# Keys of the second sequence's second group formed by seven half-size products

**Trace summary.** How to read it: one execution, slowest core, us unless ns; L and a number is a source line. 1 busy time by engine, 2 the same in 40 slices (tenths; PEclk the granted TensorE clock), 3 DMA queues, 4 the chain that set the end, 5 groups by cost and what they waited for, 6 DMA issues and landing times.

```text
span 1581.7 us, 21742 instructions; the slowest of 8 cores (1573.9 to 1581.7 us)
## 1 busy us (share of the span) xinstructions
PE 1533.3 (97%) x7360; PEld 711.7 (45%) x7360; DVE 823.1 (52%) x1602; ACT 436.8 (28%) x814; POOL 347.2 (22%) x285
## 2 busy tenths in 40 slices
PE   7998999999999999999999999999999999999994
PEld 3443444444444444445444444444444454444441
DVE  4636654211434656566776664322325566656566
ACT  4534453222211112122433344212211221122121
POOL 0214820520110101011331850350020101101021
PEclk9999999999999999999999999999999999999997
DMA  8888988113353444435897679412152433445341
GB/s 237 228 218 249 266 226 227 54 45 103 113 123 60 94 108 97 94 89 132 180 228 206 167 181 241 130 54 83 64 172 53 115 82 84 110 96 102 84 106 53
DMA packets 226557, 211.66 MB, mean 134 GB/s; under 512 B 176528, under 2 KB 176528, under 8 KB 226448
## 3 DMA queue, kind: packets, MB, share of 16 engines
q1 hardware_dynamic: 198112, 133.19, 35.7%
q10 hardware_dynamic: 19264, 44.05, 9.0%
q0 software_dynamic: 9072, 33.03, 6.8%
HBM read 122.16 MB, written 45.09 MB: 106 GB/s over the span
## 4 chain that ended last, share of the span: by engine, by line
PE 79%; DVE 8%; DMA 4%; issue 3%; ACT 3%; SPq 1%; POOL 1%; DVEq 0%; ACTq 0%; POOLq 0%
PE ps L861 7%; PE ps L859 7%; PE ps L860 7%; PE ps L840 6%; PE ps L844 6%; PE ps L842 6%; PE ps L894 6%; PE ps L881 5%; PE ps L880 5%; PE ps L882 5%; PE ps L819 5%; PE ps L818 5%; PE ps L820 5%; DMA qt<-qn 2%; SPq L500 1%
## 5 line engine op out<-in xcount | busy, mean ns | idle before, releaser
L859 PE MATMUL ps<-kg,qb 128*128 128x512 bf16 (+3 forms) x640 | 219.2, 347 | 0.0
L860 PE MATMUL ps<-kg,qb 128*128 128x512 bf16 (+3 forms) x640 | 219.2, 347 | 0.0
L861 PE MATMUL ps<-kg,qb 128*128 128x512 bf16 (+3 forms) x640 | 218.9, 347 | 0.0
L765 POOL TENSOR_TENSOR yy<-xc,yy 128x1024 f32<-128x1024 f32 x31 | 72.8, 2348 | 649.0 <-ACT yy L1071 649.0
L880 PE MATMUL ps<-v,pt 128*128 128x512 bf16 x544 | 206.2, 379 | 0.0
L881 PE MATMUL ps<-v,pt 128*128 128x512 bf16 x544 | 206.2, 379 | 0.0
L882 PE MATMUL ps<-v,pt 128*128 128x512 bf16 x544 | 206.2, 379 | 0.0
L894 PE MATMUL ps<-wfb,qt 128*128 128x512 bf16 x512 | 120.2, 389 | 23.8 <-DMA qt<-qn 23.3
L950 ACT ACTIVATE stc<-stc,c 128x1 f32<-128x1 f32 x96 | 28.2, 294 | 392.2 <-DVE stc L1307 207.9
L1218 DVE TENSOR_TENSOR kg<-ps,kg 128x512 bf16<-128x512 f32 x64 | 43.8, 688 | 139.1 <-ACT kg L1000 139.0
L1049 ACT ACTIVATE row<-row,stc 128x1024 f32<-128x1024 f32 (+7 forms) x48 | 43.1, 898 | 243.7 <-DVE stc L1285 243.7
(11 more groups left out here) (181 smaller groups left out, 2738.1 us busy)
## 6 DMA issues: line engine op xcount, KB each, us to landing
ring<-wv_s ACTq DMA_DIRECT2D x56, 512.0 KB, 4.7
qb<-q_s SPq DMA_DIRECT2D x32, 512.0 KB, 4.8
xc<-x POOLq DMA_DIRECT2D x31, 512.0 KB, 5.0
out<-yy POOLq DMA_DIRECT2D x31, 512.0 KB, 5.6
ring<-h_s ACTq DMA_DIRECT2D x28, 512.0 KB, 4.5
xin<-x SPq DMA_DIRECT2D x24, 512.0 KB, 5.5
wv_s<-vso SPq DMA_DIRECT2D x4, 1792.0 KB, 11.2
q_s<-ko SPq DMA_DIRECT2D x12, 512.0 KB, 4.8
```

The costliest lines, as they stand in the source:

```text
L859: T.matmul(ps[:, 0:w], qh, kh, start=(j == 0), stop=False)
L860: T.matmul(ps[:, 0:w], qh, kl, start=False, stop=False)
L861: t = T.matmul(ps[:, 0:w], ql, kh, start=False, stop=(j == EC - 1 and k + 1 < len(ws)))
```

**Old kernel.**

| what | value |
|---|---|
| time, median of 3 runs | 1579.72 us (1578.06 to 1581.03) |
| the profiled execution: its time, its span on the slowest core | 1582.73 us, 1581.7 us |
| spans of the eight cores | 1573.9 to 1581.7 us |
| TensorE busy (share of the span) | 1533.3 us (97%) |
| VectorE, ScalarE, GpSimd busy | 823.1, 436.8, 347.2 us |
| chain that ended last, by engine | PE 79%, DVE 8%, DMA 4%, issue 3%, ACT 3% |
| mean DMA rate | 134 GB/s |

**Task.**

```python
def attn(x, WQ, WK, WV):                       # 16 x 2048 x 1024
    q, k, v = x @ WQ.T, x @ WK.T, x @ WV.T
    scores = q @ k.T * 1024 ** -0.5            # causal
    return softmax(mask(scores)) @ v
x = x + layernorm(attn(layernorm(x)))
x = x + layernorm(ffn(layernorm(x)))           # rms norm, 8-bit rounding, one product, bias
```

**Patch.** For the second sequence's second group the 16 direct key units (384 matmuls) are replaced by the same seven products as the values have, with 28 units of 12 matmuls (336). Their results pass through ScalarE and VectorE as those of the value products do. The products read S1 to S4 of H, which GpSimd makes during attention of the first sequence: eight rounds, one in each of the tiles 2 to 9, each with two loads, ten instructions ahead of the tile's addition, and one store. The input sums of that group, made under the direct key units before, are made under the value products of the first group (twelve) and under the key products (four). All product units, of the values too, use other PSUM banks than before: 4 to 7 and 0 to 3 in place of 2 to 5 and 0, 1, 6, 7.

```diff
+    def k_out(G, name, r):
+
+        t = kg[:, r + 4 * int(name[1] == "2"), 2 * G + int(name[2] == "2")]
+        return t, t.rearrange("p a c -> p (a c)").bitcast(F32)
+
+    def by_products(s, G):
+
+        return s > 0 and G == 1
...
+    SUMS_V = {(2 + i // 4, i % 4): i for i in range(4)}
+    SUMS_V.update({(4, 2): 4, (4, 3): 5, (5, 0): 6, (5, 1): 7, (6, 0): 8, (6, 1): 9, (6, 2): 10,
+                   (6, 3): 11})
+    SUMS_K = {(0, 2): 12, (0, 3): 13, (1, 1): 14, (1, 3): 15}
+
     def sums_at(G, w):
         return [w] if G else SUMS_AT.get(w, [])
+
+    phases = [(kind, s, G) for s in range(NSEQ) for G in range(2) for kind in ("K", "V")
+              if kind == "V" or by_products(s, G)]
...
-        elif key[0] == "V":
-            b = ((2, 3, 4, 5), (0, 1, 6, 7))[PROD[key[3]][2]][key[4]]
+        elif key[0] in ("V", "K"):
+            b = ((4, 5, 6, 7), (0, 1, 2, 3))[PROD[key[3]][2]][key[4]]
             last["kg"] = 3
...
+        elif PROD[k][0] in S_NAMES:
+            eng.wait_ge(hw_out, 16 * N_HW)
+            src = hss_d[S_NAMES.index(PROD[k][0]), 2 * r:2 * r + 2].rearrange("j p c -> p j c")
         else:
-            wait_full(eng, "KG", s, G, 1 if G else a, b)
-
-    def load_item(eng, n):
-        if items[n][0] == "KG":
-            out, src = ring[n % 4], h_d[items[n][4]]
-        else:
-            _, _, _, k, r = items[n]
-            out = ring[n % 4].rearrange("p (j c) -> p j c", j=2)
-            src = wvs_d[W_OPS.index(PROD[k][0]), 2 * r:2 * r + 2].rearrange("j p c -> p j c")
+            i, f = int(PROD[k][0][1]) - 1, int(PROD[k][0][2]) - 1
+            src = h_d[4 * i + 2 * r:4 * i + 2 * r + 2, :, f * E:f * E + E].rearrange(
+                "j p c -> p j c")
...
+        def weight_load(n):
+
+            r, q = n // 2, n % 2
+            if n == 0:
+                wait_full(GP, "AV", 0, 3, 1)
+                GP.wait_ge(hs_out[0], 16)
+                GP.wait_ge(hs_out[1], 16)
+            else:
+                GP.wait_ge(hw_out, 16 * n)
+            for i in range(2):
+                GP.dma_start(out=hw[:, 2 * i:2 * i + 2],
+                             in_=h_d[4 * i + r].rearrange("p (k a c) -> p k a c", k=2, a=2)
+                             [:, :, :, q * 256:q * 256 + 256]).then_inc(hw_in, 16)
+
+        def weight_sums(n):
+
+            r, q = n // 2, n % 2
+            GP.wait_ge(hw_in, 32 * (n + 1))
+            a11, a12, a21, a22 = [hw[:, i] for i in range(4)]
+            s1, s2, s3, s4 = [hs[:, i] for i in range(4)]
+            then(GP.tensor_tensor(hs[:, 2:4], a21, a22, ALU.add))
+            then(GP.tensor_tensor(s1, s3, s4, ALU.add))
+            then(GP.tensor_tensor(hs[:, 2:4], a11, a21, ALU.subtract))
+            GP.tensor_tensor(s2, s1, a11[:, 0], ALU.subtract)
+            then(GP.tensor_tensor(s3, s3, s4, ALU.add))
+            then(GP.tensor_tensor(s2, s2, a11[:, 1], ALU.subtract))
+            then(GP.tensor_tensor(s4, a12[:, 0], s2, ALU.subtract))
+            then(GP.tensor_tensor(s4, s4, a12[:, 1], ALU.add))
+            then(GP.tensor_copy(hw[:, :, 0], hs))
+            then(GP.tensor_tensor(hw[:, :, 1], hs, hw[:, :, 0], ALU.subtract))
+            GP.dma_start(out=hss_d[:, r, :, q * 512:q * 512 + 512].rearrange("o p c -> p o c"),
+                         in_=hw.rearrange("p o a c -> p o (a c)")).then_inc(hw_out, 16)
+
...
+                if s == 0 and NSEQ > 1 and 2 <= i < N_HW + 2:
+                    weight_sums(i - 2)
...
+                if s == 0 and NSEQ > 1 and i >= 1:
+                    if i < N_HW + 1:
+                        weight_load(i - 1)
...
+        def key_product(s, g, k):
+            _, b, _, starts, _, _ = PROD[k]
+            for r in range(4):
+                key = ("K", s, g, k, r)
+                ps = PS[bank[key]]
+                if r == 0 and b in T_NAMES:
+                    T.wait_ge(v_tl, sums_before(s, g) + 12 + T_NAMES.index(b) + 1)
+                if r == 0 and k == 0:
+                    for c in range(4):
+                        wait_lt(T, s, 8 + 2 * c)
+                if r % 2 == 0:
+                    wait_item(T, item["K", s, g, k, r // 2])
+                wait_empty(T, *key)
+                wt = ring[item["K", s, g, k, r // 2] % 4][:, r % 2 * E:r % 2 * E + E]
+                if PROD[k][0] in S_NAMES:
+                    wt = wt.rearrange("p (q a f c) -> p a q f c", q=2, a=2, f=2)
+                    blocks = [[wt[:, a, j // 2, j % 2] for j in range(4)] for a in range(2)]
+                else:
+                    wt = wt.rearrange("p (a f c) -> p a f c", a=2, f=4)
+                    blocks = [[wt[:, a, j] for j in range(4)] for a in range(2)]
+                for j in range(4):
+                    hi, lo = blocks[0][j], blocks[1][j]
+                    T.matmul(ps, hi, b_cols(g, b, 0, j), start=(starts and j == 0), stop=False,
+                             skip_group_check=not starts)
+                    T.matmul(ps, hi, b_cols(g, b, 1, j), start=False, stop=False,
+                             skip_group_check=not starts)
+                    t = T.matmul(ps, lo, b_cols(g, b, 0, j), start=False, stop=(j == 3),
+                                 skip_group_check=not starts)
+                t.then_inc(full[bank[key]], 1)
+
...
+                if by_products(s, g):
+                    for k in range(7):
+                        key_product(s, g, k)
+                else:
+                    for h, e in kg_units(g)[N_TAIL if s and not g else 0:]:
+                        keys(s, g, h, e)
                 for k in range(7):
                     value(s, g, k)
-            for h, e in kg_units(1):
-                wait_free(T, "KG", s, 1, h, e)
+            if by_products(s, 1):
+                T.wait_ge(v_vl, 12 * (phases.index(("K", s, 1)) + 1))
+                for k in range(7):
+                    for r in range(4):
+                        wait_free(T, "K", s, 1, k, r)
+            else:
+                for h, e in kg_units(1):
+                    wait_free(T, "KG", s, 1, h, e)
             for i in range(-1, NCH + 1):
                 if i + 1 < NCH:
                     score(s, i + 1)
                 if i == 0:
-                    T.wait_ge(v_vl, 24 * (s + 1))
+                    T.wait_ge(v_vl, 12 * (phases.index(("V", s, 1)) + 1))
                 if 0 <= i < NCH:
                     for h in range(len(halves(i))):
                         attend(s, i, h)
...
+                        product_step("V", s, g, k, c)
+                        if g == 0 and by_products(s, 1) and (k, c) in SUMS_V:
+                            sum_hi(s, 1, SUMS_V[k, c])
...
+                            product_sum("K", s, g, k, c)
+                            if PROD[k][4] != "keep":
+                                product_lo("K", s, g, k, c)
+                            if (k, c) in SUMS_K:
+                                sum_lo(s, 1, SUMS_K[k, c])
+                else:
+                    for h, e in kg_units(g)[N_TAIL + 1 if s and not g else 0:]:
+                        kg_step(s, g, h, e)
...
```

More of the change, by code:

```diff
@@ L46, in build_nc @@
     wvs_d = ext("wv_s", [7, 4, 128, E], BF16, "Internal")
+    hss_d = ext("hs_s", [4, 4, 128, E], BF16, "Internal")
     q_d = ext("q_s", [NSEQ * NCH, 128, 2 * E], BF16, "Internal")
@@ L107, in build_nc @@
     ident_f = tf[:, 0, 0:128]
+    hw = v[:, 14].rearrange("p h a c -> p (h a c)").rearrange("p (o a c) -> p o a c", o=4, a=2)
+    hs = v[:, 15].rearrange("p h a c -> p (h a c)").bitcast(F32).rearrange("p (o c) -> p o c", o=4)
     tmp = [tmps[:, 0], tmps[:, 1]]
@@ L176, in build_nc, with b_cols @@
     T_NAMES = ["T1", "T2", "T3", "T4"]
+    S_NAMES = ["S1", "S2", "S3", "S4"]
+    def b_cols(G, name, a, j):
+        b = slice(j * 128, j * 128 + 128)
+        if name in ("B11", "B21"):
+            return v[:, 8 * G:8 * G + 4, ("B11", "B21").index(name), a, b]
+        if name in ("T2", "T3"):
+            return v[:, 8 * G + 4:8 * G + 8, ("T2", "T3").index(name), a, b]
+        return ko[:, :, ("B12", "B22", "T1", "T4").index(name), a, b]
+    def k_out(G, name, r):
[3 more added lines that the diff above has]
+        return s > 0 and G == 1
     def col(i):
@@ L185, in build_nc @@
     wv_ld = nc.alloc_semaphore("wv_ld")
+    hw_in = nc.alloc_semaphore("hw_in")
+    hw_out = nc.alloc_semaphore("hw_out")
     wf_ld = [nc.alloc_semaphore(f"wf_ld{i}") for i in range(2)]
@@ L312, in fills @@
             for G in range(2):
-                for h, e in kg_units(G)[N_TAIL if s and not G else 0:]:
-                    yield ("KG", s, G, h, e), 0
+                if by_products(s, G):
+                    for k in range(7):
+                        for r in range(4):
+                            yield ("K", s, G, k, r), 0
+                else:
+                    for h, e in kg_units(G)[N_TAIL if s and not G else 0:]:
+                        yield ("KG", s, G, h, e), 0
                 for k in range(7):
@@ L369, in build_nc @@
         for G in range(2):
```

(108 more changed lines are left out.)

**Outcome.** The edit cost 2.3% of the run time.

The changed kernel takes 1616.95 us (median of four runs, 1613.47 to 1620.21). Its ratio to the kernel before, measured beside it, is 1.0228 (95% interval 1.0212 to 1.0244): slower by 2.3%, where 1570 us were forecast.

What follows compares the result with a forecast made beforehand. TensorE was taken to bound the stretch where the change acts. From 1579.7 us, less 10.4 (fewer matmuls) and 1 (banks), plus 1.5 (late additions), came 1569.8 us; predicted 1570 us, range 1566 to 1576.5.

Steps and rivals of the forecast that it cites:

- 48 fewer matmuls: Second sequence's group-two keys: 336 matmuls for 384 save 10.4 us; key products take about 73 us, not 83.
- The new banks: Value products' 1.8 us wait for evacuation of the last direct key units may go; counted as 1 us gained.
- Twelve input sums: Under the first group's value products: twelve splits fit beside VectorE's 33 and ScalarE's 31 busy of 73 us; TensorE stays fed.
- A round of GpSimd: First attention: about 25 us per tile against additions 20.3 us apart; some additions 3 to 8 us late, charged 1.5 us.
- The strongest way to the other side: First attention: GpSimd rounds of 16 us or more, TensorE loses some 15 us, giving 1584 us; chance of slower 0.07.

Runs made afterwards that it cites:

- the four variants that were run first: Changed kernel without loads (1583.54 us), without the ten instructions (1599.45), with loads later (1605.54); kernel before with new banks and twelve early input sums (1586.10).

**Why the prediction was wrong.**

Main cause: in the first sequence's attention GpSimd's loads of the weight went out together with the transposition that the dense product waits for. The stretch between GpSimd's additions for tiles 1 and 10 grew from 225.2 to 259.6 us. On core 4 of the changed kernel the transposition took 10.9 us in the median there in place of 5.6, TensorE waited 28.0 us for it in place of 4.2, and its mean granted clock was 0.74 in the 20 us around the longest wait. Two runs carry this: without the loads, but with all of GpSimd's instructions, the kernel took as long as before (ratio 1.0004); with the same loads and instructions only in another order (loads ahead of the tile's addition, sums behind it) the stretch took 228.6 us. How the loss divides between the held-up transposition and the sums that stand ahead of the addition was not separated.

1. *48 fewer matmuls at 0.216 us are worth 10.4 us, all on the path.* Right in mechanism. The stretch with the key products became 8.5 us shorter (124.3 to 115.8 us); TensorE waited there 0.6 to 3.6 us, by core, for a load of the weight, which accounts for most of what is missing to 10.4.

2. *The new banks give back about 1 us.* Not isolated. The first addition came 2.7 us earlier in the median of the cores (489.3 to 486.6 us), and 1.2 to 2.9 us earlier in the four variants that were run first, all with the new banks; each of these is a single profile.

3. *Twelve input sums fit under the first group's value products, since VectorE is busy for 33 of 73 us.* Wrong by 6 us. From the last addition of the first attention to the last of these products it took 124.4 us in place of 118.2, and with the sums moved early but direct keys and no weight work (and the new banks) 125.1 us. The 33 us were read from 937 to 1010 us on core 1, a stretch that begins 20 us late: there the last of these products start at 989.2 us, and in the stage's own 73 us VectorE was busy for 38.

```profile
L840 PE MATMUL ps<-ring,kg x96: 379/379/379, 229.0 to 989.2; 128*128 128x512 bf16 x96
```

```profile
917.30:990.00 72.70, 72.70 (x338) 32.99 (x337) 38.15 (x59) 35.07 (x61) 18.85 (x15) 1.00 0.90 218
```

That share would still have seemed to leave room, and it was an average. With the sums moved, TensorE waited 3.9 us in two pieces near the stage's end for VectorE's evacuation of a PSUM bank, and soon after the second wait its matmuls started 0.43 us apart in place of 0.22. VectorE works in order; splits of sums and the normalisation of the next rows stood in front of the evacuation, and that normalisation took 2.17 us beside GpSimd's part of the sums, where it had taken 1.22.

4. *A round of GpSimd takes about 12 us of instructions; store and load follow at 5.6 us each, about 25 us a tile; additions come 3 to 8 us late, for 1.5 us in all.* This is the step that failed, and it is the main one: the stretch from the addition of tile 1 to that of tile 10 grew by 34.4 us. The instructions' size was right (536.1 to 547.0 us for the first round) and they alone cost 4 us in that stretch (the run without loads). What failed is the price of the load: it was taken as a wait of GpSimd alone, at the duration of a transfer that meets nothing. The question left out was what else is in flight at that moment. It stood in the trace: before the change, on core 4, the output store's issue ended at 578.73 us and the transposition began at 578.74, and the two met so in 71 of 88 tiles of the eight cores. VectorE and GpSimd bring each other to this point: the store's issue, when it overlaps VectorE's rounding for the transposition, ended 0.12 us behind that rounding each time.

5. *The strongest way to the other side: rounds of 16 us and more, lateness that builds up, VectorE waiting for the output buffer, 1584 us.* The place was right and the mechanism was not: rounds of instructions stayed at 11 us, and TensorE waited for the transposition, while no wait of VectorE for the output store shows between 520 and 780 us.

The GpSimd instructions were not innocent: without them, but with the loads, the kernel took 1599.45 us in place of 1616.95, since loads and transposition then met only at some tiles. With them, both strings of work started by one joint landing ended in the next joint issue. And moving the loads behind the dense product freed the transposition (3.8 us) but made the additions late, and took 1605.54 us: of the 34 us lost between the additions of tiles 1 and 10 it kept 23, so freeing the transposition is not enough while the sums stand ahead of the addition.

Without the collision the change still gives nothing: on cores 4 to 7 the reordered kernel stands at 1582.5 against 1577.7 us. In the medians of these cores 8.5 us are gained in the keys, 5.6 lost ahead of them (122.7 for 117.1) and 3 in the first attention (228.6 for 225.7 between tiles 1 and 10), which leaves nothing; where the remaining 4.8 us of the slowest core arise stays open.

Open: what in the DMA engines lets two 256 KB loads hold up a transposition by a further 5 us, where a 512 KB store issued at the same moment, with a residual load issued just before it, costs it 2 to 3 (5.2 to 6.5 us in place of some 3.0 to 3.8). Pieces of 2 KB in place of 512 bytes changed the landing only from 10.6 to 9.8 us on core 7.

**What to carry to other kernels.**

Work put on an idle engine brings transfers with it: before placing them, look up at what time the trace issues the transfers that the bound engine waits for, and place the new ones away from those. Two engines that bring each other into step, as VectorE and GpSimd did here, make such a meeting come back at nearly every tile. In GpSimd's list here it paid to put background work behind the addition that others wait for, with its loads well ahead of it; try the same in any engine's in-order list. A low busy share of a stage does not show room for work ahead of an evacuation; find the stage's own bounds in the trace, and look at the stretch just before its end.

**What the runs showed of the hardware.**

On core 4 of the changed kernel two loads of 256 KB issued by GpSimd had landed, and the first sum began, 2.9 us after the end of their issue when no transposition was beside them (issue over at 533.16 us, first sum at 536.09) and 11.7 us after it beside one. The Trainium skill, "DMA: Bandwidth & Descriptors", section "Anatomy of one DMA — SWDGE (gpsimd) path", gives a fit of 2.0 us plus bytes over 436,000 per us; the estimate from it, 2.6 us for 256 KB, agrees with the undisturbed loads to 0.3 us, and the trace decides against it beside a transposition. Both transfers pay: the transposition of 128x1024 bf16 took up to 12.8 us where it had a median of 5.6. In the kernel before it landed in 3.0 to 3.8 us where the nearest store was over 2 us away and in 5.2 to 6.5 us where GpSimd's store was issued with it.

VectorE and GpSimd hold each other up. In the kernel before a one-column VectorE instruction took 0.16 us in all 72 cases without a GpSimd instruction beside it, and up to 1.10 us beside GpSimd's addition; in 66 of the 71 tiles in which the output store met the transposition it was stretched and ended 0.01 to 0.02 us behind the addition. GpSimd's issue of the output store took 0.54 us alone and 0.76 to 0.81 us across VectorE's rounding, and ended 0.12 us behind it in all 71 such tiles.

An idle stretch of TensorE of 9.2 us cost more than itself: the next sixteen matmuls took 5.50 us in place of 3.45. One of 3.4 us in the kernel before was followed by sixteen in 5.30 us.
